# Two-layer scan with patch embedding on one core: B of the second layer and the residual copy in other slots, three first groups embedded whole

**Profile.** The page is one execution under the profiler, slowest core; times in us unless marked ns, Lnnn a source line. Parts: engine busy times, 40 slices in busy tenths (PEclk is TensorE's granted clock), DMA queues, the critical chain, the costliest instruction groups (busy, mean ns, idle before and its releaser), DMA issues. The chain is left out here.

```text
span 3885.1 us, 81666 instructions
## 1 busy us (share of the span) xinstructions
PE 3552.1 (91%) x28555; PEld 1779.9 (46%) x28555; DVE 2811.4 (72%) x3987; ACT 2695.5 (69%) x4835; POOL 2256.8 (58%) x1647
## 2 busy tenths in 40 slices
PE   4899999999999999999999974999999999995998
PEld 1233333333333333333333322566666666665998
DVE  2699999999999999999999972344445544435666
ACT  1688888888888888888888852455555555532554
POOL 1577777778877777877877860133333333323444
PEclk8899999999999999999999975899999999977999
DMA  9655554555555544555552002011111111102332
GB/s 103 66 59 52 53 53 53 55 59 59 59 59 56 52 53 53 53 57 59 59 59 32 5 5 83 25 39 38 36 33 42 42 33 39 36 26 71 94 95 76
DMA packets 255080, 201.96 MB, mean 52 GB/s; under 512 B 47602, under 2 KB 245433, under 8 KB 254680
## 3 DMA queue, kind: packets, MB, share of 16 engines
q1 hardware_dynamic: 235368, 162.91, 34.7%
q0 software_dynamic: 12544, 28.69, 2.1%
q10 hardware_dynamic: 6768, 5.15, 0.5%
HBM read 156.29 MB, written 42.79 MB: 51 GB/s over the span
## 5 line engine op out<-in xcount | busy, mean ns | idle before, releaser
L422 POOL TENSOR_TENSOR hc<-h_ring,c_st 128x870 f32<-128x870 f32 x688 | 1287.8, 1879 | 461.4 <-DVE h_ring L414 423.9
L414 DVE TENSOR_TENSOR_SCAN h_ring<-a,dx_ps 128x870 f32<-128x870 f32 x688 | 1352.7, 1966 | 37.1 <-ACT a L399 13.6
L305 PE MATMUL dt_ps<-dt,spread 32*128 32x435 f32 x2752 | 851.0, 582 | 20.3 <-ACT a L399 16.5
L407 DVE TENSOR_TENSOR dx_ps<-dx_ps,b_st 128x870 f32<-128x870 f32 x688 | 727.3, 1057 | 182.8 <-PE dx_ps L305 172.8
L399 ACT ACTIVATE a<-dt_ps,a_neg 128x432 f32<-128x432 f32 x1376 | 774.4, 615 | 75.8 <-PE dt_ps L305 64.5
L305 PE MATMUL dx_ps<-dtx,spread 32*128 32x435 f32 x2752 | 692.4, 579 | 30.4 <-DVE h_ring L414 30.1
L1216 DVE TENSOR_REDUCE mx<-s_ps 128x4 f32<-128x580 f32 x320 | 243.7, 762 | 523.7 <-PE s_ps L1185 520.1
L305 PEld LDWEIGHTS dx_ps<-dtx,spread 32*128 32x128 f32 x2752 | 208.3, 184 | 473.4 <-issue 342.6
L1291 POOL TENSOR_TENSOR oT<-o_sb,rec 128x290 f32<-128x290 f32 x128 | 99.9, 804 | 473.6 <-ACT rec L1283 473.6
L305 PEld LDWEIGHTS dt_ps<-dt,spread 32*128 32x128 f32 x2752 | 309.3, 185 | 137.5 <-ACT a L399 131.7
L389 PE MATMUL y_ps<-hc,gather 128*32 128x435 f32 x2752 | 326.6, 546 | 8.0 <-POOL hc L422 8.0
(11 more groups left out here) (291 smaller groups left out, 5603.1 us busy)
## 6 DMA issues: line engine op xcount, KB each, us to landing
xg<-in_x_dram SPq DMA_DIRECT2D x387, 143.0 KB, 7.1
xg<-in_x_dram SPq DMA_DIRECT2D x387, 137.5 KB, 14.4
rows_c<-rows SPq DMA_DIRECT2D x152, 129.0 KB
h<-outb SPq DMA_DIRECT2D x43, 217.5 KB, 15.7
hT<-h SPq DMA_DIRECT2D x32, 290.0 KB, 3.0
hW<-h SPq DMA_DIRECT2D x32, 256.0 KB, 3.3
rows<-rows_b,where_int POOLq DMA_INDIRECT x160
out_dram<-res_c,target POOLq DMA_INDIRECT x152
```

Source lines behind the costliest of these rows:

```text
L305: return pe.matmul(out, spread[32 * r:32 * (r + 1), q, :, :].rearrange("d e n -> d (e n)"), src[32 * r:32 * (r + 1), :], start=True, stop= ...
L407: nc.vector.tensor_tensor(u.rearrange("p (k t) -> p k t", k=2), dx_ps[j % 2][:, :].rearrange("p (k t) -> p k t", k=2)[:, :, 0:T], b_st[l][ ...
L414: nc.vector.tensor_tensor_scan(h[r][:, :, :].rearrange("p k t -> p (k t)"), a[r][:, :, :, :].rearrange("p k g l -> p (k g l)"), u, 0.0, AL ...
L422: nc.gpsimd.tensor_tensor(hc[j][:, :, :], h[r][:, :, :], c_st[l][:, :].rearrange("p (o t) -> p o t", o=1).broadcast_to([P, 2, T]), ALU.mul ...
```

**Old kernel.**

- time, median of 3: 3888.57 us (3881.5 to 3890.1)
- profiled execution: 3886.95 us, span 3885.1 us
- PE (TensorE) busy: 3552.1 us, 91%
- DVE (VectorE) busy: 2811.4 us, 72%
- ACT (ScalarE) busy: 2695.5 us, 69%
- POOL (GpSimd) busy: 2256.8 us, 58%
- scan (line 414, 688 times): 1352.7 us, 1966 ns each
- multiply by B (line 407, 688 times): 727.3 us, 1057 ns each; idle before 182.8 us, of which 172.8 us ended by the matmuls into dx_ps

**Computes.**

```python
proj = jnp.einsum('bnp,dp->bnd', patches, W) + b              # 143 patches of 16 x 16 x 3
h = concat([cls_tok, concat([cls, proj]) + pos_emb])
h_in = _layernorm(h)
for i in range(2):
    A = -jnp.exp(A_log[i])
    Bm = h_in @ W_B[i] + b_B[i]
    Cm = h_in @ W_C[i] + b_C[i]
    dt = jax.nn.softplus(h_in @ W_dt[i] + b_dt[i])
    a = jnp.exp(dt[..., None] * A)
    u = (dt * h_in)[..., None] * Bm[:, :, None, :]
    _, hs = jax.lax.associative_scan(_combine, (a, u), axis=1)
    y = jnp.einsum('bln,bldn->bld', Cm, hs) + D_skip[i] * h_in
    y = jax.nn.gelu(y, approximate=False) @ W_mix[i] + b_mix[i]
    h_in = h_in + (_layernorm(y) * ln_g[i] + ln_b[i])
h = h + (h_in @ W_dec + b_dec)
```

**Change tried.** B of layer 1 is made and read in slot 6 instead of slot 1, and the residual copy of layer 0 moves from slot 0 to slot 4. Group 2 is embedded whole, too, with its columns copied by VectorE at the start of round 2. The embedding of group 1 moves from the end of round 0 to slots 0 to 3 of round 1, two columns in each, and that of group 2 stands in slot 3 of round 2; from group 3 on the halves are as before. The order in which the steps take `mm_ps` and the counts waited for follow from that.

```diff
--- before.py
+++ after.py
@@ -61,8 +61,8 @@
 HALF_E = PSZ // 2
 PATCHES = G * NPATCH
 
-AT = dict(center=(0, None), var0=(1, None), dt=(4, 0), dt_sum=(5, 2), b=(6, 1), c=(7, 4), gelu=(2, 2), mix=(3, 3),
-          var=(5, 5), norm=(6, 5), dec=(None, 7), out=(None, 7), hin0=(2, None), resid=(0, 3))
+AT = dict(center=(0, None), var0=(1, None), dt=(4, 0), dt_sum=(5, 2), b=(6, 6), c=(7, 4), gelu=(2, 2), mix=(3, 3),
+          var=(5, 5), norm=(6, 5), dec=(None, 7), out=(None, 7), hin0=(2, None), resid=(4, 3))
 GELU_SET = "gelu_and_others"
 EXP_LN_SET = "natural_log_exp_and_others"
 
@@ -292,7 +292,7 @@
         mm_free, top_made = sem("mm_free"), sem("top_made")
         flat = lambda t: t[:, :, :].rearrange("d g l -> d (g l)")
         patches_of = lambda t: t[:, :, 2:L]
-        parts_done = lambda g: g + 1 if g < 2 else 2 * g
+        parts_done = lambda g: g + 1 if g < 3 else 2 * g - 1
         mm = mm_ps[:, 0:T]
 
         def quarter(j, k):
@@ -324,7 +324,7 @@
 
         def copy_first(dve, g):
 
-            dve.wait_ge(x_in[g % 2], every_image)
+            dve.wait_ge(x_in[g % 2], every_image * (g // 2 + 1))
             at_least(dve, embedded, g)
             for e in range(HALF_E):
                 nc.vector.tensor_copy(xc[0:2 * ROWS, e, :], columns_of(xg[g % 2], e)).then_inc(copied_first, 1)
@@ -333,7 +333,7 @@
 
             act.wait_ge(x_in[g % 2], every_image * (g // 2 + 1))
             for e in es:
-                act.wait_ge(embedded, 2 if g == 2 else part_of(g - 1, e // (HALF_E // 2)) + 1)
+                act.wait_ge(embedded, 3 if g == 3 else part_of(g - 1, e // (HALF_E // 2)) + 1)
                 nc.scalar.activation(xc[0:2 * ROWS, e, :], columns_of(xg[g % 2], e), ACT.Copy).then_inc(copied, 1)
 
         def embed(pe, g, half, es, taken=None):
@@ -343,18 +343,18 @@
             first, last = (0, HALF_E) if half is None else (HALF_E // 2 * half, HALF_E // 2 * (half + 1))
             for e in es:
                 k = 2 * ROWS + 2 if e == 0 else 2 * ROWS
-                if g < 2:
+                if g < 3:
                     pe.wait_ge(copied_first, HALF_E * g + e + 1)
                 else:
-                    pe.wait_ge(copied, HALF_E * (g - 2) + e + 1)
-                ins = pe.matmul((y_ps if g < 2 else mm_ps)[:, 0:PATCHES], w_tok[0:k, e, :], xc[0:k, e, :],
+                    pe.wait_ge(copied, HALF_E * (g - 3) + e + 1)
+                ins = pe.matmul((y_ps if g < 3 else mm_ps)[:, 0:PATCHES], w_tok[0:k, e, :], xc[0:k, e, :],
                                 start=(e == first), stop=(e == last - 1))
             if es[-1] == last - 1:
                 ins.then_inc(embedded, 1)
 
         def part_of(g, half):
 
-            return g if half is None else 2 * g - 2 + half
+            return g if half is None else 2 * g - 3 + half
 
         def take_embedded(act, g, half):
 
@@ -364,7 +364,7 @@
                 nc.scalar.activation(patches_of(h0[g]), y_ps[:, 0:PATCHES].rearrange("d (g p) -> d g p", g=G),
                                      ACT.Copy).then_inc(emb_read, 1)
             else:
-                at_least(act, h0_made, g - 2)
+                at_least(act, h0_made, g - 3)
                 nc.scalar.activation(h0_half[half][:, :], mm_ps[:, 0:PATCHES], ACT.Copy).then_inc(mm_free, 1)
 
         def add_halves(pool, g, taken):
@@ -377,7 +377,7 @@
         def begin_y(pe, l, s, g):
 
             at_least(pe, gelu_made, s)
-            pe.wait_ge(emb_read, 2)
+            pe.wait_ge(emb_read, 3 if s else 2)
             pe.matmul(y_ps[:, 0:T], skip[:, l, :], hin_of(l, g), start=True, stop=False,
                       skip_group_check=True).then_inc(y_begun, 1)
 
@@ -424,10 +424,10 @@
                                     ALU.mult).then_inc(hc_made, 1)
 
         def pre0_pe_center(pe, g, taken):
-            if g < 2:
-                pe.wait_ge(emb_read, parts_done(g))
+            if g < 3:
+                pe.wait_ge(emb_read, g + 1)
             else:
-                pe.wait_ge(h0_made, g - 1)
+                pe.wait_ge(h0_made, g - 2)
             at_least(pe, mm_free, taken)
             pe.matmul(mm, center[:, :], flat(h0[g % 4]), start=True, stop=True).then_inc(h0c_mm, 1)
 
@@ -598,23 +598,23 @@
         def embedded_in(r):
 
             g = r // 2 + (2 if r % 2 else 1)
-            return (g, 1 - r % 2) if r and g < ngroup else None
+            return (g, 1 - r % 2) if 3 <= g < ngroup else None
 
         COPIES = (((6, (0, 1)), (7, (2, 3))), ((4, (4,)), (6, (5, 6)), (7, (7,))))
 
         def copied_in(r, j):
 
             g = r // 2 + 2
-            return [] if r == 0 else [(g, es) for slot, es in COPIES[r % 2] if slot == j and g < ngroup]
+            return [] if r < 2 else [(g, es) for slot, es in COPIES[r % 2] if slot == j and g < ngroup]
 
         def pairs_before(pre, pairs):
 
             return PAIRS * (pre[1] if pairs is None else pre[1] - 1)
 
-        BEFORE_EMB = {(None, 0): ("center", "var0", "dt", "b", "c"), (None, 1): ("dt", "b"), (0, None): (), (1, None): (),
-                      (0, 0): ("center", "var0"), (1, 1): ("dt", "b"), (None, None): ()}
-        AFTER_EMB = {(None, 0): (), (None, 1): ("c",), (0, None): ("mix", "var"), (1, None): ("mix", "var", "dec"),
-                     (0, 0): ("mix", "dt", "var", "b", "c"), (1, 1): ("mix", "c", "var", "dec"), (None, None): ()}
+        BEFORE_EMB = {(None, 0): ("center", "var0", "dt", "b", "c"), (None, 1): ("dt",), (0, None): (), (1, None): (),
+                      (0, 0): ("center", "var0"), (1, 1): ("dt",), (None, None): ()}
+        AFTER_EMB = {(None, 0): (), (None, 1): ("c", "b"), (0, None): ("mix", "var"), (1, None): ("mix", "var", "dec"),
+                     (0, 0): ("mix", "dt", "var", "b", "c"), (1, 1): ("mix", "c", "var", "b", "dec"), (None, None): ()}
 
         def order_in(r, post, pre):
 
@@ -636,10 +636,10 @@
         def _(sp):
             def images(g):
 
-                if g < 4:
+                if g < 5:
                     sp.wait_ge(copied_first, HALF_E * (g - 1))
                 else:
-                    sp.wait_ge(copied, HALF_E * (g - 3))
+                    sp.wait_ge(copied, HALF_E * (g - 4))
                 load_images(sp, g)
 
             def store(g):
@@ -694,9 +694,13 @@
                         post_pe_var(pe, post[1], at["var"])
                     if here("dec", j, post):
                         post1_pe_dec(pe, post[1], post[2], at["dec"])
-                    if r == 0 and j == 7:
-                        pe.wait_ge(emb_read, 1)
-                        embed(pe, 1, None, range(HALF_E))
+                    if r == 1 and j < 4:
+                        if j == 0:
+                            pe.wait_ge(emb_read, 1)
+                        embed(pe, 1, None, range(2 * j, 2 * j + 2))
+                    if r == 2 and j == 3:
+                        pe.wait_ge(gelu_made, 1)
+                        embed(pe, 2, None, range(HALF_E))
                     if emb is not None and j == 2:
                         embed(pe, *emb, range(HALF_E // 2 * emb[1], HALF_E // 2 * (emb[1] + 1)), at["emb"])
 
@@ -710,6 +714,8 @@
                 if r == 0:
                     take_embedded(act, 0, None)
                 for j in range(PAIRS):
+                    if r == 1 and j == 4:
+                        take_embedded(act, 1, None)
                     if emb is not None and j == 3:
                         take_embedded(act, *emb)
                     if pairs is not None and j + 1 < PAIRS:
@@ -736,9 +742,8 @@
                         pre_act_c(act, pre[0], pre[1], pairs_before(pre, pairs))
                     if here("out", j, post):
                         post1_act(act, post[2], at["dec"])
-                    if r == 0 and j == 7:
-                        take_embedded(act, 1, None)
-                        copy_columns(act, 2, range(HALF_E // 2))
+                    if r == 2 and j == 5:
+                        take_embedded(act, 2, None)
                     for g, es in copied_in(r, j):
                         copy_columns(act, g, es)
 
@@ -753,6 +758,8 @@
                 if r == 0:
                     copy_first(dve, 0)
                     copy_first(dve, 1)
+                if r == 2:
+                    copy_first(dve, 2)
                 for j in range(PAIRS):
                     if pairs is not None:
                         scan_pair(dve, pairs[0], pairs[1], j)
```

**After the run.** The kernel now needs 3.4% more time.

The change made the kernel slower: 4013.15 us (median of 4, 4008.13 to 4036.89) against 3885.77 us before, a ratio of 1.034 (95% interval 1.0296 to 1.0384), 127 us more. The profiled execution of after took 4036.89 us, with a span of 4035.2 us.

What follows compares the result with a forecast made beforehand. It took VectorE's order to set the steady pace, with a 2.95 us stop for TensorE every two rounds. 18 us from about 41 stops plus 18 net at the head made 36 off 3888.6: 3852 us, range 3818 to 3882.

Steps and rivals of the forecast that it cites:

- the steady rounds: Scan rounds after the head: 0.45 us less at each of about 41 VectorE stops, 18 us saved.
- the head: Rounds 0 to 2: embedding of group 1 split up, ScalarE's wait for images gone; about 21 us, 18 net.
- The credit for the residual copy: Slot 0: ScalarE's decay no longer held up by the copy, about 0.55 us off each stop in two rounds.
- the wait for B in slot 1: TensorE's 1.3 us wait for ScalarE's read goes, but earns no credit: dt spreads in slot 2 still follow the decay.
- The price of B in slot 6: Some 0.1 us subtracted per two rounds, as TensorE waits 1.1 us for top there anyway.
- a longer embedding in round 2: Head: embedding grows from four columns (3.15 us) to eight; with matmuls spread over slots, minus 3 us.
- The other side that was named: B in slot 6 delays TensorE; slot 2's embedding adds a stop of 1 us or more; about 3910 us; slower 0.08.

**Why the prediction was wrong.**

**The outcome and its main cause.** The kernel went from 3885.8 to 4013.2 us, 127 us slower, where 36 us faster was forecast. The cause is TensorE's clock. In slot 1 of every odd round (one round is one layer's scan of a group, in eight slots) the change took B's matmul away and put nothing in its place. The granted clock then fell from 1.00 (2.4 GHz) to 0.50 (1.2 GHz), and the embedding of slot 2 ran in large part or wholly at that clock (5.21 us in a usual round, 6.09 in one of the worst, instead of 3.15). VectorE, which waits for what TensorE writes behind it, stopped for 5.7 us in most odd rounds and for 7.7 in a few, instead of 2.95. Between 200 and 2100 us the mean clock was 0.93 instead of 1.00. With six matmuls of 72 columns put into slot 1, whose results nobody reads, the clock was 1.00 again and the kernel took 3879.4 us; with the same six in slot 6 it took 4088.3 us. With B alone put back in slot 1 it took 3847.8 us, faster than before.

**The step that failed.** The prediction added up stops and waits and took every TensorE duration of the kernel before as fixed; it had no term for the clock. By its sum the steady rounds would become 18 us shorter. Up to the start of the last scan they became 153 us longer (128.7 in all, with 24.4 won at the head), and 140.7 of these went away with those six matmuls, the filler, in slot 1: 2312.3 against 2453.0 us, about 3.4 us for each of 41 odd rounds. The durations of before hold only at a clock of 1.00, and the change took work away from an engine whose clock fell when that work was gone.

**The credit for the residual copy held.** The prediction said that the wait for B in slot 1 was worth little by itself, since the next spreads of dt (the matmuls that lay dt out over the states) follow a decay of ScalarE's, and credited 0.55 us in two rounds for moving the residual copy. Measured, with B in slot 1: the stop went from 2.95 to 2.42 us, and the last scan came 21.8 us sooner, 0.53 us for each of 41.

**The price of B in slot 6 was too low.** The prediction took 0.1 us in two rounds, since TensorE waits there for another tile (top) for 1.1 us anyway. With the clock whole there is a stop of 0.84 us in each even round that isn't there with B in slot 1, and the last scan comes at 2312.3 instead of 2278.1 us: 34 us, 0.83 us for each of 41. (The filler stands in one of these two, so its own time is in that; but the changed kernel without it has the same 0.84 us.) A part of the error is a misread row: the 1.1 us are the idle time of the weight loads (PEld), which run beside the matmuls. The matmuls themselves waited at most 0.4 us for top, and at most 0.6, not 1.3, for B in slot 1 (kernel before, 200 to 2100 us: total, times, longest):

```profile
PE mm_ps L492 <- ACT sp_relu L474: 21.2, 37, 0.6
...
PE mm_ps L567 <- POOL top L558: 13.8, 37, 0.4
```

The two matmul passes for B take 1.00 us, more than that. How the rest of the 0.84 us comes about was not taken apart. This price alone outweighs the residual copy: even at full clock the two moves together lose 12 us against a kernel that has the change at the start alone (2312.3 against 2299.9).

**The head gained more than was said.** The prediction had 21 us for the start of the kernel (rounds 0 to 2) less 3 for a longer embedding in round 2. Round 3 began 27.3 us earlier, and with that part of the change alone the kernel took 3868.3 us against 3893.9, 26 us. Three stops of VectorE in round 1 went away, 13.60, 1.29 and 4.05 us, and the sum had named only the first; the first multiply came 7.0 us sooner. And the embedding of group 2 in eight columns, put at minus 3 us, cost nothing: from VectorE's last scan of round 1 to its first multiply of round 3 it took 20.8 us instead of 22.1, with the copying of the columns (6.16 us), now VectorE's, inside that gap.

**The ledger**, by the start of the last scan: head -24.4 us, residual copy -21.8, B in slot 6 +34.2, clock +140.7; sum +128.7, against 127 us measured. The last two terms rest on the kernel with the filler: what the filler itself takes is in the +34.2 and missing from the +140.7.

**The other side that was named** (slot 6 makes TensorE late for the even round's embedding, a second stop of 1 us or more, about 3910 us) was right in kind, with 0.84 us, but it is 34 of the 175 us lost, and the clock has the rest. The range was drawn around stops at full clock, and had no room for a fall of the clock.

**The rule that bears on it.** The Trainium skill, "TensorE: Matmul & The Clock Gate", "Part 1: The HAM clock gate", says that the default state is the throttled one and that activity releases the throttle, with 1.2 and 2.4 GHz as its two levels. By that rule the trace agrees as to the levels and the direction: the clock rows of the changed kernel go from 1.00 to 0.50 and back in each odd round, after the slot from which a matmul was taken. What counts as activity no run here shows.

**What stays open.** Whether the clock fell because of the wait of 0.86 us, because only spreads stood around it, or because of both, was not separated: the filler takes the wait's place as well as B's. With the longer wait (1.41 us, residual copy back in slot 0) the low clock lasted about 14 us in every odd round instead of mostly 7, the mean clock was 0.88 and the kernel took 4130.9 us, 118 us more. That speaks for the wait having a part, and no more than that: before the change TensorE also waited up to 0.6 us in that slot, and the clock held. Why the low clock lasts 7 us in most rounds and twice that in some is open too.

**What to carry to other kernels.**

When a change moves work off TensorE in some stretch, ask what is left there before asking what is saved: in this kernel a matmul of about 1 us was worth over 3 us an odd round for where it stood. Look at the granted clock stretch by stretch in every profile, before comparing waits; where it falls once a period, try a few matmuls that nobody reads in the thin place, and see whether it is the clock or the dependency that costs. Don't take the idle time of the weight loads for that of the matmuls. Take the parts of a combined change one by one: here the best of the kernels run was the change without its first item, 1.15% faster than before.

**What the runs showed of the hardware.**

- The granted clock fell from 1.00 to 0.50 with TensorE marked busy most of the time: 3.87 of 4 us, then a wait of 0.86 us, then the fall. It fell so in all 38 odd rounds between 200 and 2300 us and came back after about 7 us in most, about 14 in some.
- Over the stretch from 200 to 2100 us TensorE was 96% busy before and 98% after, with clocks of 1.00 and 0.93: the busy share went up though less was done, as each matmul took longer at the low clock.
- Six matmuls of 72 columns (1.56 us for their twelve passes) in slot 1 lifted the mean clock of 1900 us from 0.93 to 1.00; in slot 6 it was 0.90.
- A start flag on spare columns of a bank disturbed the sum in the other columns of that bank; the same matmuls without the flag (3879.4 us) did not.
